# Macaron transformer block: tables loaded in another place, down weights over 352 columns, key tiles in a free order, and new orders, homes and banks

## What was changed

ScalarE's first hand-placed table load stands ahead of its first copy, and the one for the exponential moves up by several calls. The down weights are coded over 352 columns instead of 384, and the 32 padding columns are cleared in the coded weights. Key tiles are visited in a written-out order, with a buffer of probabilities for each of the ten steps. A few buffers share memory. All engine lists, the engines of some steps, and the PSUM banks are new.

```diff
-    STEPS = [(t, kt) for t in range(NT) for kt in (t, *range(t))]
+    STEPS = [(0, 0), (1, 0), (1, 1), (2, 1), (2, 2), (2, 0), (3, 0), (3, 3), (3, 2), (3, 1)]
-    RING = 8
-        probs = sb("probs", RING * G * J * P)
+        probs = sb("probs", len(STEPS) * G * J * P)
-        s_xdeq = Signal("x_quantised", "GGGGGGGV")
+        s_xdeq = Signal("x_quantised", "GGGGGGVV")
-        s_hdiv = Signal("h_divided", "GGGGVGGGGV")
+        s_hdiv = Signal("h_divided", "GGGGGGGGVG", (0, 1, 2, 3, 5, 4, 6, 7, 8, 9))
-        s_hdeq = Signal("h_quantised", "GVGVGGGGVV")
+        s_hdeq = Signal("h_quantised", "GGVGGGGGGV", (0, 1, 2, 3, 5, 4, 6, 7, 8, 9))
-        s_hTe = Signal("h_evacuated", "AAAAAAAVVV")
+        s_hTe = Signal("h_evacuated", "AAAAAAAAAV", (0, 1, 2, 3, 5, 4, 6, 7, 9, 8))
-        s_x1T = Signal("x1_ready", "AVAA")
-        s_xout = Signal("out_ready", "AAVV")
+        s_x1T = Signal("x1_ready", "AAAA")
+        s_xout = Signal("out_ready", "AVAA")
-        s_astd = Signal("a_eps", "VVVV")
-        s_v = Signal("v_ready", "VVAV")
+        s_astd = Signal("a_eps", "GVVV")
+        s_v = Signal("v_ready", "AAVV")
-        s_rot = Signal("rotated", "VGVV")
+        s_rot = Signal("rotated", "VGGG")
-        s_khi = Signal("k_high", "AAVV")
-        s_qhi = Signal("q_high", "AAVV")
-        s_klo = Signal("k_low", "VVVV")
-        s_qlo = Signal("q_low", "VVVV")
+        s_khi = Signal("k_high", "VAVV")
+        s_qhi = Signal("q_high", "AVVV")
+        s_klo = Signal("k_low", "GVGG")
+        s_qlo = Signal("q_low", "VGVV")
-        s_qTe = Signal("qT_evacuated", "AVVA")
+        s_qTe = Signal("qT_evacuated", "AVVV")
-        s_odiv = Signal("o_ready", "VVVG")
+        s_odiv = Signal("o_ready", "GVVG")
+        CODED = (FP, FP, FF)
+        coded = lambda buf, n: buf[:, n * FP:n * FP + CODED[n]]
-                dve.memset(wraw[:, 2 * FP + FF:3 * FP], 0.0).then_inc(w_padded, 1)
+                dve.memset(wq[:, 2 * FP + FF:3 * FP], 0.0).then_inc(w_padded, 1)
@@ scalar @@
-            load_weights(); evac_x0(0); load_table(0, ACT.Silu); square_x(0); magnify(qw, 0); evac_x0(1)
-            magnify(qx, 0); magnify(qw, 1); evac_x0(2); evac_x0(3); square_x(1); square_x(2); evac_w(0); evac_x(0)
+            load_weights(); load_table(0, ACT.Silu); evac_x0(0); square_x(0); magnify(qw, 0); evac_x0(1)
+            magnify(qx, 0); evac_x0(2); evac_x0(3); magnify(qw, 1); evac_wqkv(); square_x(1); evac_x(0); square_x(2)
...
-            magnify(qh, 7); evac_h(6); magnify(qh, 8); magnify(qh, 9); evac_out(1)
+            silu(7); silu(8); silu(9); evac_h(4); magnify(qh, 7); magnify(qh, 8); evac_h(6); magnify(qh, 9)
+            evac_out(0); evac_out(2); evac_h(7); evac_h(8); evac_out(3)
@@ vector, the end of the list @@
-            code(qh, 7); round_sum(qh, 8); round_sum(qh, 9); code(qh, 8); code(qh, 9); dequantise(qh, 8)
-            dequantise(qh, 9); evac_out(2); evac_h(7); evac_h(8); evac_h(9); evac_out(3)
+            round_sum(qh, 7); round_sum(qh, 8); code(qh, 7); code(qh, 8); round_sum(qh, 9); code(qh, 9)
+            dequantise(qh, 9); evac_h(9)
@@ tensor, the end of the list @@
-            transpose_h(6, s_hid.done(8)); residual(5, s_silu.done(9)); attended(1); down(5); residual(6)
-            attended(2); down(6); transpose_h(7); transpose_h(8); transpose_h(9); residual(7); attended(3); down(7)
-            down(8); down(9)
+            residual(4); residual(7, s_silu.done(6)); residual(6, s_xdiv.done(7)); keep_clock(3, 2); transpose_x(7)
...
+            gate(9, s_silu.done(7)); up(9, s_hcode.done(6)); transpose_h(4, s_hid.done(8)); attended(3)
+            transpose_h(6, s_silu.done(9)); attended(0); down(4); down(6); transpose_h(7, s_xout.done(0))
+            transpose_h(8, s_hcode.done(9)); transpose_h(9); down(7); down(8); down(9)
```

More of the change, by code:

```diff
@@ L42, in macaron_block @@
     LAST_PIECE = [max(p for p, (of, _, _) in enumerate(PIECES) if of == u) for u in range(UNITS)]
-    STEPS = [(t, kt) for t in range(NT) for kt in (t, *range(t))]
+    STEPS = [(0, 0), (1, 0), (1, 1), (2, 1), (2, 2), (2, 0), (3, 0), (3, 3), (3, 2), (3, 1)]
+    DIAGONAL = [STEPS.index((t, t)) for t in range(NT)]
     FIRST_STEP = [min(m for m, (of, _) in enumerate(STEPS) if of == t) for t in range(NT)]
@@ L46, in macaron_block @@
     PAIR = G // 2
+    MASKED = (True, False, False, False)
+    VALUES_FIRST = {"V": 2, "A": 0}
+    HIDDEN_FIRST = 1
     TOGETHER = {0: 1, 1: 1, 2: 1, 3: 1}
@@ L51, in macaron_block @@
     SQUARED_LATE = ()
-    RING = 8
[L55 to L72, removed]
+    W_BANK = (2, 7, 3)
+    WBIG_BANK = (0, 7, 5)
+    CW_BANK = (1,)
+    X0_BANK = (3, 4, 1, 6)
+    XC_BANK = (3, 5, 6, 1, 3, 5, 0, 7)
+    XBIG_BANK = (2, 0, 4, 3, 6, 4, 1, 5)
+    X_BANK = (2, 2, 4, 2, 6, 0, 1, 5)
+    G_BANK = (2, 2, 3, 7, 1, 0, 1, 2, 5, 2)
+    U_BANK = (7, 7, 5, 6, 4, 1, 6, 0, 4, 6)
+    HBIG_BANK = (6, 4, 7, 6, 4, 6, 6, 5, 0, 6)
+    H_BANK = (5, 4, 4, 6, 4, 2, 2, 3, 6, 5)
+    D_BANK = (3, 5, 2, 4, 3, 0, 7, 1)
+    P_BANK = (3, 5, 2, 4)
+    NORM_BANK = (7, 3, 3, 3)
+    K_BANK = (6, 2, 6, 4)
+    Q_BANK = (7, 7, 7, 0)
+    SCORE_BANK = (5, 0, 6, 0, 0, 4, 1, 4, 6, 4, 1, 6, 2, 0, 2, 4, 2, 4, 2, 6)
+    PV_BANK = (2, 0, 7, 7)
     with ExitStack() as ctx:
@@ L81, in macaron_block, with __init__ @@
         class Signal:
-            def __init__(self, name, homes):
-                self.homes = homes
+            def __init__(self, name, homes, order=None):
+                self.homes, self.order = homes, list(order or range(len(homes)))
                 self.raised = {e: sem(f"{name}_{e}") for e in sorted(set(homes) - {"-"})}
@@ L94, in done @@
             def done(self, n):
-                return self.of(n), self.homes[:n + 1].count(self.homes[n])
+                return self.of(n), [self.homes[k] for k in self.order[:self.order.index(n) + 1]].count(self.homes[n])
         x, x0T, x1T, x_out = (sb(n, T) for n in ("x", "x0T", "x1T", "x_out"))
@@ L116, in macaron_block @@
         sg, h, ha, ht = (sb(n, NT * FF) for n in ("sg", "h", "ha", "ht"))
-        th = sb("th", NT * FF)
+        th = wt
         hscale, hinv = (sb(n, NT * HB) for n in ("hscale", "hinv"))
         hq, hT = sb("hq", NT * FP), sb("hT", NT * FP)
-        asquare, avareps, arstd, aeps = (sb(n, c) for n, c in (
-            ("asquare", NT * D), ("avareps", NT), ("arstd", NT), ("aeps", NT)))
+        asquare = square
+        avareps, arstd, aeps = (sb(n, NT) for n in ("avareps", "arstd", "aeps"))
         qk, sq, rc, rs, rot = (sb(n, NT * HK * HD) for n in ("qk", "sq", "rc", "rs", "rot"))
@@ L128, in macaron_block @@
         v_sb = sb("v_sb", NT * G * ROWS)
-        probs = sb("probs", RING * G * J * P)
+        probs = sb("probs", len(STEPS) * G * J * P)
         pv_sb, rden = sb("pv_sb", NT * J * P), sb("rden", NT * H)
-        o_tok, oT = sb("o_tok", NT * D), sb("oT", NT * D)
+        o_tok, oT = (wa[:, n * NT * D:(n + 1) * NT * D] for n in range(2))
         psum = ctx.enter_context(nc.psum_tensor("psum", [P, 8 * 512], F32))
@@ L307, in _ @@
                 sp.dma_start(wo_sb[g * ROWS:(g + 1) * ROWS, :], group_rows(g)).then_inc(l_wo, 16)
-            for t in range(NT):
+            for t in (1, 0, 2, 3):
                 sp.wait_ge(*s_xout.done(t))
@@ L388, in rotate, with eps_a, low_q, low_k @@
                                    ALU.add).then_inc(s_rot.of(t), 1)
+            def eps_a(t):
+                pool.wait_ge(*s_arstd.done(t))
+                pool.tensor_scalar(aeps[:, t:t + 1], avareps[:, t:t + 1], arstd[:, t:t + 1], ROOT_EPS, ALU.mult,
+                                  ALU.mult).then_inc(s_astd.of(t), 1)
+            def low_q(t):
+                pool.wait_ge(*s_qhi.done(t))
+                pool.tensor_tensor(q_parts(t)[:, :, 2:4, :], twice(span(qn, t, H * HD)),
+                                  q_parts(t)[:, :, 0:2, :].bitcast(F32), ALU.subtract).then_inc(s_qlo.of(t), 1)
+            def low_k(t):
+                pool.wait_ge(*s_khi.done(t))
+                pool.tensor_tensor(k_parts(t)[:, :, :, 1, :], twice(span(kn, t, G * HD)),
+                                  k_parts(t)[:, :, :, 0, :].bitcast(F32), ALU.subtract).then_inc(s_klo.of(t), 1)
             def divide_o(t):
@@ L393, in divide_o, with hide_later @@
                                    ALU.mult).then_inc(s_odiv.of(t), 1)
[L395 to L400, removed]
+            def hide_later(n):
                 t, pair = n // 2, n % 2
-                m = STEPS.index((t, t))
-                behind_vector(passed)
+                m = DIAGONAL[t]
                 pool.wait_ge(*s_exp.done(2 * m + pair))
-                chunk = cols(probs, m % RING * 2 + pair, PAIR * J * P).rearrange("p (h q) -> p h q", q=P)
+                chunk = cols(probs, m * 2 + pair, PAIR * J * P).rearrange("p (h q) -> p h q", q=P)
@@ new lines, in _ @@
+            dequantise(qx, 1); back_x(2); divide_blocks(qw, 2); root_x(3); dequantise(qx, 2); back_x(3)
```

(93 more changed lines are left out.)

142 lines of the change are left out of this document (46 added, 96 removed).

## The computation

```python
def fp4_quant_dequant(x):                       # blocks of 16 along the last dim
    scale = max(max|xb| / 6, 1e-12)
    idx = jnp.searchsorted(_MID, jnp.abs(xb / scale))
    return _GRID[idx] * sign(xb) * scale
def ffn(x):                                     # w_gate, w_up: 352 x 128; w_down: 128 x 352
    h = silu(fp4_linear(x, w_gate)) * fp4_linear(x, w_up)
    return fp4_linear(h, w_down)
def attn(x):
    q, k, v = split(x @ w_qkv)                  # 128, 32, 32 columns
    q, k = rope(l2_norm(q)), rope(l2_norm(k))
    return softmax(causal(q k^T / sqrt(8))) v @ w_o
x = x + 0.5 * ffn(layernorm(x))
x = x + attn(layernorm(x))
x = x + 0.5 * ffn(layernorm(x))
```

## Baseline

| what | before |
|---|---|
| time, median of 3 runs | 71.33 us (71.33 to 71.39) |
| span of the profiled execution, slowest core | 69.6 us (cores 69.1 to 69.6) |
| TensorE / VectorE / ScalarE / GpSimd busy | 62.6 / 57.3 / 52.3 / 39.2 us |
| chain that ended last | TensorE 48%, VectorE 21%, issue 10%, GpSimd 8%, ScalarE 5%, DMA 4% |
| exponentials (L538), 20 of 128x1024 | 19.2 us, 1026 ns each |
| table loads on ScalarE | four of 1.28 us each (one at L443, three at L430) |
| granted TensorE clock | 1.00 nearly throughout |

### Its profile

One profiled execution on the slowest core, in us unless ns is written; L12 is line 12 of the kernel. 1 busy time (PEld: TensorE's weight loads), 2 busy tenths in 40 slices (PEclk: granted clock), 3 DMA queues, 4 the chain that ended last, 5 costly groups with the idle time before them and its releaser, 6 DMA issues.

```text
span 69.6 us, 1409 instructions; the slowest of 8 cores (69.1 to 69.6 us)
## 1 busy us (share of the span) xinstructions
PE 62.6 (90%) x387; PEld 39.9 (57%) x387; DVE 57.3 (82%) x233; ACT 52.3 (75%) x127; POOL 39.2 (56%) x84
## 2 busy tenths in 40 slices
PE   0999987999999899999998999989999998899960
PEld 0989673544768688655352426347322377789850
DVE  0167999999999999999899698677988898989940
ACT  2458658865668998999999998899999597547300
POOL 5712889887765939833494902737920653484200
PEclk9999999999999999999999999999999999999999
DMA  0877100000000000000000000000000000010111
GB/s 0 218 123 212 29 10 0 0 0 5 0 14 5 0 0 0 0 0 0 0 0 0 5 0 0 9 0 0 0 0 0 0 0 9 0 38 0 36 39 38
DMA packets 2535, 1.38 MB, mean 20 GB/s; under 512 B 352, under 2 KB 2528, under 8 KB 2528
## 3 DMA queue, kind: packets, MB, share of 16 engines
q1 hardware_dynamic: 2384, 1.23, 6.8%
q10 hardware_dynamic: 144, 0.07, 0.5%
HBM read 1.03 MB, written 0.26 MB: 19 GB/s over the span
## 4 chain that ended last, share of the span: by engine, by line
PE 48%; DVE 21%; issue 10%; POOL 8%; ACT 5%; DMA 4%; DVEq 0%; POOLq 0%
PE psum L984 14%; PE psum L972 7%; PE psum L880 5%; PE psum L889 5%; PE psum L926 4%; DMA wraw<-in_L_ffn_w_gate 4%; POOL wa L336 4%; DVE psum L578 3%; PE psum L866 2%; PE psum L898 2%; PE psum L872 2%; POOL rstd L349 2%; POOL xq L342 2%; DVE qp L740 1%; PE psum L946 1%
## 5 line engine op out<-in xcount | busy, mean ns | idle before, releaser
L538 ACT ACTIVATE probs<-psum 128x1024 f32<-128x1024 f32 x20 | 19.2, 1026 | 0.3 <-PE psum L972 0.2
L827 PE MATMUL psum<-ident 128*128 128x128 f32 x52 | 10.6, 332 | 1.9 <-POOL ident L322 1.9
L984 PE MATMUL psum<-probs,v_sb 128*32 128x512 f32 x80 | 10.4, 603 | 0.2 <-issue 0.2
L827 PEld LDWEIGHTS psum<-ident 128*128 128x128 f32 x52 | 9.1, 242 | 2.5 <-POOL ident L322 1.9
L407 POOL TENSOR_SCALAR_AFFINE_SELECT probs<-probs 128x1024 f32<-128x1024 f32 x6 | 6.6, 1127 | 4.7 <-DVE kp L745 2.1
L336 POOL TENSOR_TENSOR ha<-h,hinv 128x352 f32<-128x352 f32 (+1 forms) x8 | 5.5, 691 | 3.6 <-DVE hinv L588 3.4
L880 PE MATMUL psum<-wT,xT 128*128 128x352 f32 (+2 forms) x20 | 7.0, 430 | 0.3
L349 POOL TENSOR_TENSOR rstd<-vareps,half 128x1 f32<-128x1 f32 x8 | 4.3, 550 | 4.7 <-ACT square L485 4.7
L889 PE MATMUL psum<-wT,xT 128*128 128x352 f32 (+2 forms) x20 | 6.7, 415 | 0.0
L972 PE MATMUL psum<-qT,kT 32*128 32x512 f32 x40 | 6.2, 493 | 0.1
L342 POOL TENSOR_TENSOR hq<-ht,hscale 128x352 f32<-128x352 f32 (+1 forms) x6 | 4.3, 722 | 3.1 <-DVE ht L604 3.1
(11 more groups left out here) (132 smaller groups left out, 159.0 us busy)
## 6 DMA issues: line engine op xcount, KB each, us to landing
out<-x_out SPq DMA_DIRECT2D x4, 64.0 KB, 1.6
wraw<-in_L_ffn_w_gate SPq DMA_DIRECT2D x1, 192.0 KB, 2.8
wraw<-in_L_ffn_w_up SPq DMA_DIRECT2D x1, 192.0 KB, 4.7
x<-x_in SPq DMA_DIRECT2D x3, 64.0 KB, 4.0
wraw<-in_L_ffn_w_down SPq DMA_DIRECT2D x1, 176.0 KB, 3.9
wqkv_sb<-in_L_attn_w_qkv SPq DMA_DIRECT2D x1, 96.0 KB, 3.7
x<-x_in ACTq DMA_DIRECT2D x1, 64.0 KB, 2.3
wo_sb<-in_L_attn_w_o SPq DMA_DIRECT2D x4, 16.0 KB
```

Source lines behind the costliest of these rows:

```text
L538: act.activation(probs[:, at:at + PAIR * J * P], psum[:, first:first + PAIR * 512], ACT.Exp, scale=ATT_SCALE).then_inc(s_exp.of(n), 1)
L827: pe.matmul(bank(place, P), ident[:, :], ident[:, :], start=True, stop=True)
L984: ins = pe.matmul(bank(PV_BANK[t])[g * ROWS:(g + 1) * ROWS, :], cols(v_sb, kt * G + g, ROWS), group_probs(m, g), start=m == FIRST_STEP[t], ...
```

## A guess before measuring

No single engine bounds the kernel; the chain of waits changes hands. From 71.33 us, 0.3 (start), 0.3 (VectorE) and 0.4 (tail) come off, giving 70.33, or 70.4 with some loss in the attention; range 69.6 to 71.4.

## On the chip

Slower: a run takes 0.73% more time than it did.

| what | before | after |
|---|---|---|
| time, median of 20 runs | 71.38 us (71.20 to 71.69) | 72.74 us (71.46 to 73.18) |
| ratio after / before | | 1.0073 (95% interval 1.0041 to 1.0104) |
| executions with a core at a mean clock of 0.970 to 0.974 | none of the 56 that ran beside the experiments (no core of 448 below 0.996) | 15 of 20, 23 of 160 cores |
| span of such a core / of the other cores | – | 71.0 / 69.6 us (medians) |
| time of the executions without such a core | 71.38 us | 71.56 us (five, 71.46 to 71.83) |

The change made the kernel slower: by 1.9% in the medians, by 0.7% in the ratio, which leaves 12 of the 15 executions with a fallen clock out as if they were disturbed, while here the falls belong to the kernel, as the experiments show. The profiled execution of after is one without a fall: 71.46 us. Its cores span 69.3 to 69.7 us, against 69.1 to 69.6 before.

What follows compares the result with a forecast made beforehand.

Steps and rivals of the forecast that it cites:

- The prediction put the attention at nothing: In the attention, TensorE is busy 5.00 of 5 us with unchanged products, so new key order and moved copies gain 0.
- The table load gives 0.3 us at the start.: Weight coding at the start: loading the table before ScalarE's first copy starts the first magnify about 0.5 us earlier; 0.3 counted.
- 0.3 us of about 1 us of work taken off VectorE reach the path.: From about 22 to 32 us: VectorE loses about 1 us of work before the exponentials; 0.3 us counted on the path.
- 0.4 us at the tail.: Tail: the last residual and attended products move ahead of the last transposes, no longer standing before down; 0.4 us gained.
- The strongest way to the other side: From 25 to 30 us: GpSimd gets about 2 us more work and delays the exponentials; 72.0 us, slower at 0.16.

## Looking back

### Why the prediction was wrong

The prediction was 70.4 us, with a range from 69.6 to 71.4, and faster with a chance of 0.78. It was 72.74 us. The main cause is TensorE's clock: in 15 of 20 executions one to three of the eight cores show a mean granted clock of 0.970 to 0.974 and span 71.0 us instead of 69.6, and the time is that of the slowest core. A second cause took the gain from the cores whose clock stayed up: in the profiled executions they end 0.17 us earlier than before the change, where the prediction had 1.0, and over all executions they are no shorter (69.6 us in the median, 69.5 and 69.4 before).

**The prediction put the attention at nothing, as TensorE is busy 5.00 of 5 us there and its products stay the same: this is the step that failed**, twice.

- *The clock.* The prediction took TensorE's busy time for all that matters of it. The new order left a stretch of about 3.5 us, with the first scores, in which TensorE is listed as busy, but over 2 us of that are score products on 32 of its 128 rows. With two small full-array products (together 0.71 us in the timeline) added in this stretch and nothing else changed, no core of 96 fell, where 23 of 160 did; with TensorE's wait of 0.79 us near 41 us removed instead, 13 of 96 still did. No profile of the changed kernel itself caught a fall. One of a variant did, the changed kernel with two moved mask products put back and a GpSimd mask held: it shows the granted clock at 0.50, 1.2 of 2.4 GHz, from 33.15 to 36.56 us, directly behind the stretch, and the sixth exponential 1.5 us late. The Trainium skill, page "TensorE: Matmul & The Clock Gate", section "What's actually happening", describes a clock with these two levels, set by how busy the engine has been; the trace agrees in the levels, 1.00 and 0.50. The kernel before without its two filler products had been expected to fall too. TensorE was idle for 0.78 us in this stretch there, and the clock stayed up in 96 of 96 cores. So idle time alone isn't the measure; which property of the products is, the runs don't settle. Moving the two mask products back left 5 of 88 cores with a fall and did not end them.
- *A shared way into memory.* GpSimd's masks of 1.09 us each no longer wait for VectorE. One of them ran beside VectorE's division of tile 1, whose two inputs lie in SBUF: 1.23 us instead of 0.29. TensorE waited 0.79 us for it, and the lead of the exponentials shrank from 0.86 to 0.31 us. From the first exponential to the last weighting products it is 23.94 us, against 23.00 before the change; with that mask held until the division was done, 23.12. So but for the overlap the zero would nearly have held on these cores. With the mask held, the cores whose clock stayed up went from 69.6 to 68.9 us, and the executions without a fall to 71.17 us beside 71.58 of the kernel before. Where in one core the division began 13 ns ahead of the mask and not with it, it took 0.29 us, and that core ended 0.7 us before the others. The Trainium skill, page "GPSIMD Engine Reference", section "1. Specifications", says that GpSimd's SBUF interfaces are shared with VectorE, with contention for VectorE instructions with two SBUF inputs; the trace agrees, 1.23 against 0.29 us.

**"The table load gives 0.3 us at the start."** The prediction had the first magnify wait for the load alone. Moved by itself on the kernel before, the load gave nothing (71.54 beside 71.58 us): the first magnify started at 6.19 instead of 6.24 us, because the square ahead of it waits for VectorE, and the second weight's at 7.74 instead of 7.65. In the changed kernel the first magnify is earlier (5.85), but the second weight's is not (7.78), and yet the changed kernel leads by 0.56 us at the first gate product. So the lead comes from other parts of the new start, and the cause was mis-assigned. One candidate: TensorE transposes the second input tile at 6.15 instead of 6.82 us, and the gate product follows by 4.7 and 4.6 us; where that tile landed 0.4 us later, the gate product came 0.4 us later too. Whether the load had to move for it, no run shows.

**"0.3 us of about 1 us of work taken off VectorE reach the path."** Mis-sized the other way: the lead grew from 0.56 to 1.04 us until the first exponential, so 0.5 us did. GpSimd was busy for 5.00 of 5 us there, which the prediction named as the danger, and the chain went over it, but it did not cost the lead.

**"0.4 us at the tail."** The two product groups did leave the place between the last transposes and the down products (0.44 us). But the transposes themselves came 11.67 us behind the last weighting products instead of 11.57, the down products now wait for the last copy (0.95 instead of 0.68 us), and of the lead it is 0.09 us between the last weighting products (0.08) and the end (0.17).

The strongest way to the other side that the prediction gave, GpSimd delaying the exponentials, named 72.0 us; the time was near by luck, as the mechanism was another: the first exponential started 1.04 us earlier.

### What to carry to other kernels

Where a reordering takes filler or full-array products away from a stretch with small-tile products, read the granted clock of every core in many executions, not in one profile: a fall in one core of seven decides a time that is the slowest of eight. Before an engine's memory-to-memory steps are let run free, look which two-input VectorE steps they can fall upon, and compare that step's duration before and after. A load or wait that is taken out of an engine's list gains only if what comes last into the same join moves too.

### What the runs showed of the hardware

- TensorE's clock fell on single cores, up to three of eight in one execution. In the one fall that a profile caught, TensorE had been busy 2.86 of the 3.00 us before; the clock stayed at 0.50 from 33.15 to 36.56 us and cost the core 1.5 us. In another order it did not fall on any of 96 cores with an idle time of 0.78 us in about the same place.
- A VectorE multiplication of 128 x 128 with two SBUF inputs takes 0.29 us alone and 1.23 us beside GpSimd's select over 128 x 1024, which itself stays at 1.09 us. Where the multiplication began 13 ns ahead, it was the other way round: 0.29 us for it, 1.23 for the select.
